# Two transformer layers with routed experts: normalisation moved into the attention before it, q/k rows stored and loaded in pieces, expert results written to the output by indirect stores

## The chip, the cores and the metric

One core of one Trainium2 chip runs the whole program. The metric is the device time of one execution in microseconds (us). The runs of the kernel before gave 1449.5, 1451.27 and 1451.54 us, median 1451.27.

## The reference, cut to what matters

The input x has 2048 tokens of 128 values. Inputs and output are fp32.

```python
x = x + attn(layernorm(x))              # layer one
x = x + ffn(layernorm(x))               # layer two, below
def attn(x):        # 16 heads of 8
    q, k, v = proj(wq, bq), proj(wk, bk), proj(wv, bv)
    idx_scores = relu((x @ wqi.T + bqi) @ (x[:, :A] @ wki.T + bki).T)   # A = 2048 - 64
    _, top_idx = top_k(idx_scores, 64)  # each query sees its 64 best keys ...
    # ... and those of the last 64 keys that are not ahead of it; softmax over both together
    return out @ wo.T + bo
def ffn(x):
    x = x + msa(layernorm(x, ln1_w, ln1_b))     # full attention, 16 heads of 8
    x = x + moe(layernorm(x, ln2_w, ln2_b))
    return x
def moe(x):         # 8 experts, 128 -> 512 -> 128
    logits = x @ gate_w + gate_b
    one_hot = one_hot(argmax(logits))   # one expert for each token
    return sum over experts of one_hot * (gelu(x @ w1[e]) @ w2[e])
```

The second layer's attention is over all 2048 tokens, without a mask. Its input is y = layernorm(x); since `ffn` adds its residuals to y, the final result is x + y + expert output.

## The kernel before, in words

Tokens lie on the 128 partitions in 16 tiles (`x`, tile t holds tokens 128t to 128t+127; `y` is a second array of the same shape, laid over `tie`). Work goes in groups of four tiles, 512 tokens. The program has one instruction list for each engine, written out by hand, with semaphores between them; there is no planner.

1. **Prologue(a)**, a = 0 and 1 for the two attentions (L698 on TensorE, L1083 on VectorE): for each group, tokens are normalised and transposed, q, k and v projected, and q and k split into three bf16 parts (high, middle, low) whose sum is the fp32 value. VectorE writes the low parts last (L1127, L1129). After four groups `store_parts` (L394) stores six rows of K parts and six of Q parts to DRAM, 12 stores of 128 partitions x 4 KB; `load_k` (L401) reads K back, arranged as the operand `KA` (48 rows for each of two halves, all heads); `load_q` (L425) reads q for a group, one half of the heads at a time. VectorE meanwhile takes a bound of each row's scores (L1144) and splits it into parts; `store_shifts` (L417) transposes these with a DMA (L419), stores them in eight pieces (L422) and `load_q` reads them as three more rows of `QA` (L444). SyncE's queue issues all of these in the written order: K, q, then the shifts.
2. **Attention 0** (four groups of 64 steps): TensorE computes scores, ScalarE the exponentials, TensorE the weighted values; VectorE selects the top 64 of each row of the next group (L1177 to L1205). A group's outputs are transposed, divided, projected and added as residual (`tail_...`, L1285 to L1309) during the first 8 steps of the next group. VectorE copies outputs at steps 17, 33 and 49 and at the end.
3. **Between the layers** (L1368 to L1374): BN statistics of the last four tiles, aggregates of all 16, the inverse deviation as a power on GpSimd (L586, 16 columns) with one Newton step of four small operations on VectorE (L1061 to L1064), normalisation of 16 tiles into y, the statistics of y again (16 + 16 instructions), another power and Newton step.
4. **Attention 1**: as attention 0 without mask and selection; three score blocks of 512 columns for each exponential (L656). Expert weights are loaded behind the shifts (L509), and a DRAM array `sorted_tokens` is cleared.
5. **Gate and routing** (L1380 to L1435): GpSimd adds y to x (L583), statistics and power as above, 16 tiles normalised, transposed, turned (ScalarE, L666) and multiplied with the gate matrix (L982). A short chain on VectorE finds each token's expert and its place among the slots: 24 slot tiles of 128 places, each belonging to one expert.
6. **Experts**: GpSimd scatters 16 tiles of tokens to `sorted_tokens` with indirect DMAs (L599), SyncE loads them (L522), and for each of 24 slot tiles TensorE, ScalarE and VectorE compute the two layers; VectorE copies the expert's weights for each tile (L1442, L1449) and the result (L1460). Results are stored to `sorted_results` (L526), gathered by 16 indirect DMAs (L603), added to x (L1466) and stored in four pieces (L529).

## Time and profile before

| | |
|---|---|
| median of the runs | 1451.27 us (1449.5 to 1451.54) |
| the profiled execution, own time | 1451.51 us |
| its span | 1449.4 us |
| granted clock, mean | 0.91 of 2.4 GHz |
| busy: TensorE / ScalarE / VectorE / GpSimd | 1187.5 / 1024.6 / 502.8 / 58.8 us |

The stages by the trace, in us from the span's start: loads and statistics to 17, first prologue to 70, selection for the first group to about 150, attention 0 to 724, between the layers to 744, second prologue to 832, attention 1 to 1322, gate and routing to 1348, scatter and load to 1373, experts to 1422, gather and result to 1449.4. "Idle" of an engine is the time before an instruction in which it did nothing, with what ended it behind an arrow. Times of DMAs stand from issue to landing. A row of stretches has the stretch, its length, the busy time of TensorE, its weight loads, VectorE, ScalarE and GpSimd, the granted clock (1.00 is 2.4 GHz, 0.50 is 1.2 GHz), the busy share of the DMA engines and GB/s. On SyncE's queue a DMA's row is its issue, which lasts longer when the DMA engines are full.

### The profile page before, as it was taken

The numbers are of one execution on the slowest core, as the hardware profiler recorded it, in microseconds if no ns is written. First come the engines' busy times: TensorE is split into PE (matmuls) and PEld (weight loads), VectorE is DVE, ScalarE is ACT, GpSimd is POOL, SyncE is SP. The second block draws the span as 40 slices with busy tenths as digits, with TensorE's granted clock in tenths as the row PEclk, the third lists the DMA queues.
The fourth block names the chain that finished last, engine by engine and source line by source line (L and its number), as shares of the span: only waits on it lengthen the run. The fifth ranks groups of instructions, "written<-read, shape, count | busy, mean of one in ns | idle before, by whom it ended". The sixth has DMA issues, their size and how long they took to land.

```text
span 1449.4 us, 27424 instructions
## 1 busy us (share of the span) xinstructions
PE 1187.5 (82%) x11383; PEld 330.7 (23%) x11384; DVE 502.8 (35%) x2077; ACT 1024.6 (71%) x972; POOL 58.8 (4%) x66
## 2 busy tenths in 40 slices
PE   4742799999999999999836099999999999995192
PEld 2310122222222222222222011121111112113192
DVE  5899287338733872100167000010000001003251
ACT  2300688978897879899622099999999998992051
POOL 2100000000000000000010000000000000002404
PEclk9955799999999999999969589999999999997596
DMA  1482102001210020000005750000000000000212
GB/s 49 175 117 41 29 16 43 17 14 17 43 17 14 16 43 17 14 2 2 1 1 194 107 155 12 1 12 12 1 12 1 12 12 1 1 1 0 73 31 73
DMA packets 72226, 50.70 MB, mean 35 GB/s; under 512 B 40534, under 2 KB 65942, under 8 KB 72086
## 3 DMA queue, kind: packets, MB, share of 16 engines
q1 hardware_dynamic: 71062, 46.68, 14.4%
q0 software_dynamic: 1024, 2.10, 0.5%
q8 instruction: 94, 1.54, 0.4%
q14 instruction: 46, 0.38, 0.1%
HBM read 21.57 MB, written 18.22 MB: 27 GB/s over the span
## 4 chain that ended last, share of the span: by engine, by line
PE 60%; issue 12%; DVE 9%; ACT 9%; DMA 4%; POOL 3%; SPq 2%; POOLq 0%; DVEq 0%; ACTq 0%
PE Po L863 26%; PE SX L840 17%; ACT Pb L656 9%; PE SX L849 6%; PE Po L767 3%; DVE cand L1190 2%; DMA OT<-OT 2%; PE SX L1008 2%; SPq L400 2%; PE Po L1018 1%; PE Po L875 1%; POOL sorted_tokens L599 1%; POOL QA L603 1%; DMA q_rows<-Mq 1%; DVE sw L1177 1%
## 5 line engine op out<-in xcount | busy, mean ns | idle before, releaser
L656 ACT ACTIVATE Pb<-SX 128x1024 f32<-128x1024 f32 (+1 forms) x854 | 958.2, 1207 | 236.0 <-PE SX L849 160.3
L863 PE MATMUL Po<-Pb,VA 128*9 128x512 f32 x4096 | 537.6, 597 | 6.6 <-DVE OT L1290 4.3
L840 PE MATMUL SX<-QA,KA 51*128 51x512 bf16 x2048 | 406.5, 387 | 58.7 <-DMA QA<-shift_rows 33.0
L1290 DVE COPY OT<-Po 128x512 f32<-128x512 f32 x32 | 22.1, 691 | 649.9 <-PE Po L863 649.5
L840 PEld LDWEIGHTS SX<-QA,KA 51*128 51x128 bf16 x2048 | 94.4, 93 | 541.4 <-ACT Pb L656 433.8
L1190 DVE MAX8 cand<-sw 128x8 f32<-128x32 f32 x1024 | 122.7, 196 | 2.2
L849 PE MATMUL SX<-MT,masking 32*32 32x512 bf16 x4096 | 112.9, 388 | 0.8 <-issue 0.8
L863 PEld LDWEIGHTS Po<-Pb,VA 128*9 128x9 f32 x4096 | 61.3, 88 | 173.8 <-issue 161.2
L1177 DVE SCALAR_TENSOR_TENSOR sw<-Po,tie 128x512 f32<-128x512 f32 x48 | 33.2, 691 | 65.7 <-PE Po L767 65.6
L767 PE MATMUL Po<-kiT,qiT 64*128 64x512 f32 x96 | 53.9, 641 | 0.0
L849 PEld LDWEIGHTS SX<-MT,masking 32*32 32x32 bf16 x4096 | 35.5, 88 | 75.0 <-issue 75.0
L767 PE MATMUL SX<-kiT,qiT 64*128 64x512 f32 x32 | 27.6, 972 | 27.2 <-DVE sw L1177 26.7
L673 ACT ACTIVATE attT<-SX,colb 128x128 f32<-128x128 f32 x24 | 10.9, 457 | 45.2 <-PE SX L1000 45.2
L586 POOL TENSOR_TENSOR rs<-ve,mhalf 128x16 f32<-128x16 f32 x4 | 11.7, 2916 | 696.2 <-DVE ve L1058 696.0
L695 PE MATMUL SX<-ident,att 128*128 128x128 f32 x32 | 6.4, 332 | 38.8 <-issue 21.0
L1198 DVE MAX8 top<-cand 128x8 f32<-128x64 f32 (+3 forms) x112 | 36.7, 328 | 3.7
L1203 DVE TENSOR_SCALAR_CACHE_REDUCE Mq<-sw,top 128x2048 bf16<-128x2048 f32 x16 | 37.5, 2346 | 0.6
L1199 DVE MATCH_REPLACE8 cand<-top,cand 128x64 f32<-128x64 f32 (+3 forms) x112 | 34.7, 310 | 0.0
L1000 PE MATMUL SX<-ident,KA 128*128 128x128 f32 x24 | 6.8, 294 | 28.2 <-DMA KA<-sorted_tokens 28.2
L617 ACT ACTIVATE xT<-SX,colb 128x512 f32<-128x512 f32 x4 | 3.1, 772 | 34.4 <-PE SX L695 34.4
L875 PE MATMUL Po<-ident,OT 128*128 128x128 f32 x128 | 21.4, 292 | 6.9 <-DVE att L1296 5.3
L1008 PE MATMUL SX<-attT,KA 128*128 128x128 f32 x192 | 26.8, 285 | 0.3 <-ACT attT L673 0.3
(176 smaller groups left out, 614.2 us busy)
## 6 DMA issues: line engine op xcount, KB each, us to landing
KA<-k_rows SPq DMA_DIRECT2D x4, 1536.0 KB
QA<-q_rows SPq DMA_DIRECT2D x32, 192.0 KB
k_rows<-Ks SPq DMA_DIRECT2D x10, 512.0 KB, 4.8
q_rows<-Qs SPq DMA_DIRECT2D x10, 512.0 KB, 5.1
MT<-in_w SPq DMA_DIRECT2D x16, 256.0 KB, 5.8
sorted_tokens<-Mq SPq DMA_DIRECT2D x1, 1536.0 KB, 10.0
KA<-sorted_tokens SPq DMA_DIRECT2D x4, 384.0 KB, 5.2
sorted_results<-KA SPq DMA_DIRECT2D x4, 384.0 KB, 2.7
```

The source lines that it names most:

```text
L656: nc.scalar.activation(Pb[:, u % WRING:u % WRING + w, :], SX[:, u % RING:u % RING + w, :], ACT.Exp).then_inc(s_exp, 1)
L767: mm(index_bank(t, c)[:, 0:CHUNK], qiT[:, t * P:(t + 1) * P], kiT[:, c * CHUNK:(c + 1) * CHUNK], start=True, stop=True).then_inc(s_idx_ps, 1)
L840: last = mm(SX[:, u % RING, :], KA[rows, j, kt * P:(kt + 1) * P], QA[rows, j, :], start=True, stop=a == 1, skip_group_check=True)
L849: last = mm(SX[KEY_BLOCK * b:KEY_BLOCK * (b + 1), (4 * m + R) % RING, :], masking[rows, rows], MT[rows, g % 2, BLOCKS * g4 + b, :], start= ...
L863: last = mm(Po[32 * R:32 * R + VW, 0, :], VA[:, BLOCKS * g4 + rr, 4 * hq + R, :], Pb[:, (4 * m + R) % WRING, :], start=(r == 0), stop=(r = ...
L875: last = nc.tensor.transpose(Mi[:, i * P:(i + 1) * P], OT[:, i // 2, i % 2, tt * P:(tt + 1) * P], ident[:, :])
L1008: last = mm(Sp[:, j % 2, c * P:(c + 1) * P], w1s[:, j % 2, c * P:(c + 1) * P], xsT[:, j % 2, :], start=True, stop=True)
L1177: return v.scalar_tensor_tensor(out=sw[:, cols], in0=bank[:, 0:CHUNK], scalar=0.0, in1=tie[:, cols], op0=ALU.max, op1=ALU.add)
L1190: last = v.max(cand[:, 8 * at:8 * at + 8], sw[:, c * CHUNK + n:(c + 1) * CHUNK:CHUNK_STRIPES])
L1198: link(v.max(top8[:, :], best))
L1199: link(v.match_replace(best, top8[:, :], best, TAKEN))
L1203: link(v.tensor_scalar(Mq[:, t % 2, :], sw[:, :], top8[:, 7:8], None, ALU.is_lt, ALU.add, accum_out=masked_keys[:, t:t + 1]))
```

## The change

- `x` and `y` become the two halves of one array `xy` (tile by tile side by side); `tie` is laid over y.
- `store_parts` stores each group of 512 tokens when its parts are ready: 48 stores of 128 KB instead of 12 of 512 KB. K is loaded in four pieces by heads, with a semaphore for the first and one for the rest; in the second layer the order on SyncE's queue becomes first piece of K, first half of q, shifts, the rest.
- Statistics and normalisation of tiles 0 to 11 are done at the beginning of the last group of each attention; only the last four tiles stay behind the last residual. The second layer norm's moments of y are worked out from those of x. The addition of y to x goes from GpSimd to VectorE, the gate's turning copy from ScalarE to VectorE, and the gate of tiles 0 to 11 into steps 20 to 30 of attention 1's last group.
- Rows of `sorted_tokens` hold x + y and the gate's input together (1 KB). The residual half is loaded into `ys`, to which VectorE adds an expert's result. Token numbers are scattered into `slot_tokens` (16 indirect DMAs of 4 bytes a row), read back, and the 24 slot tiles are stored from `ys` to `out` by indirect DMAs; places without a token hold a number beyond the bound and are dropped. `sorted_results`, the gathers, the last additions and the four stores go.

```diff
+EARLY = TILES - TPG
+GATE_STEPS = tuple(20 + 4 * g for g in range(GROUPS - 1))
...
+        xy = sb("xy", [P, TILES, 2, D], F32)
+        x = xy[:, :, 0, :]
+        y = xy[:, :, 1, :]
+        tie = y
...
+                for g in range(GROUPS):
+                    cols = slice(g * QG, (g + 1) * QG)
+                    for part, slots, dram, ready, done in ((Ks, K_PART, kd_[a], s_ks, s_kd),
+                                                           (Qs, Q_PART, qd[a], s_qs, s_qd)):
+                        sp.wait_ge(ready, GROUPS * a + g + 1)
+                        for slot in range(SLOTS):
+                            src = part[:, slots[slot], cols] if slots[slot] < 2 else Lo[:, int(part is Ks), cols]
+                            sp.dma_start(dram[:, slot, cols], src).then_inc(done, 16)
+
...
+            def load_k(a, hq):
+                sp.wait_ge(s_kd, ROW_STORES * (a + 1))
                 if a:
-                    sp.wait_ge(s_qk, LUNITS)
+                    sp.wait_ge(s_qk, LUNITS - (QUADS - 1 - hq) * (GUNITS // QUADS))
+                js = slice(2 * hq, 2 * hq + 2)
-                    sp.dma_start(KA[64 * hx:64 * hx + KQ, :, :], rows[hx]).then_inc(s_ka, 16)
+                    sp.dma_start(KA[64 * hx:64 * hx + KQ, js, :], rows[hx][:, js, :]).then_inc(s_ka[min(hq, 1)], 16)
...
+            load_k(1, 0)
+            load_q(GROUPS, 0, shifts=False)
             store_shifts(1)
             sp.wait_ge(s_flag, 2)
             fine = sp.value_load(fli[0:1, GROUPS:GROUPS + 1], min_val=0, max_val=1)
             with sp.If(fine == 0):
                 sp.wait_ge(s_md, SHIFT_STORES * 2)
                 careful(1, list(range(GROUPS)), care[GROUPS])
-            for hh in range(PASSES):
-                load_q(GROUPS, hh, rows=False)
+            load_q(GROUPS, 0, rows=False)
+            load_k(1, 1)
+            load_q(GROUPS, 1)
+            for hq in range(2, QUADS):
+                load_k(1, hq)
...
+            slots = xs_rows.rearrange("(j p) (a d) -> p j a d", p=P, a=2)
+            for a, dst, done in ((1, xs, s_x), (0, ys, s_xr)):
+                for i in range(LOADS):
+                    js = slice(i * TPL, (i + 1) * TPL)
+                    sp.dma_start(dst[:, js, :], slots[:, js, a, :]).then_inc(done[i], 16)
+            sp.wait_ge(s_ids, 16 * TILES)
+            sp.dma_start(slot_token[:, :], slot_rows.rearrange("(p j) o -> p (j o)", p=P)).then_inc(s_slot, 16)
+            sp.wait_ge(s_out, 16 * SLOT_TILES)
...
+            def guess(n, first, last):
                 pool.wait_ge(s_var, n + 1)
-                nc.gpsimd.tensor_tensor(rs[:, :], ve[:, :], mhalf[:, :], ALU.pow).then_inc(s_pow, 1)
+                nc.gpsimd.tensor_tensor(rs[:, first:last], ve[:, first:last], mhalf[:, first:last], ALU.pow
+                                        ).then_inc(s_pow, 1)
...
+            guess(1, 0, EARLY)
+            guess(2, 0, EARLY)
+            guess(3, EARLY, TILES)
+            guess(4, EARLY, TILES)
...
-                nc.gpsimd.indirect_dma_start(xs_rows, bass.IndirectOffsetOnAxis(place_i[:, t:t + 1], 0), y[:, t, :],
-                                             None).then_inc(s_scat, 16)
-            pool.wait_ge(s_yst, 16 * LOADS)
+                nc.gpsimd.indirect_dma_start(xs_rows, bass.IndirectOffsetOnAxis(place_i[:, t:t + 1], 0),
+                                             xy[:, t, :, :].rearrange("p a d -> p (a d)"), None).then_inc(s_scat, 16)
+            pool.wait_ge(s_place, 3)
             for t in range(TILES):
-                nc.gpsimd.indirect_dma_start(gathered[:, t, :], None, ys_rows,
-                                             bass.IndirectOffsetOnAxis(place_i[:, t:t + 1], 0)
-                                             ).then_inc(s_gat[t // TPG], 16)
+                nc.gpsimd.indirect_dma_start(slot_rows, bass.IndirectOffsetOnAxis(row_i[:, t:t + 1], 0),
+                                             token[:, t:t + 1], None).then_inc(s_ids, 16)
+            pool.wait_ge(s_slot, 16)
+            for j in range(SLOT_TILES):
+                pool.wait_ge(s_ys, j + 1)
+                nc.gpsimd.indirect_dma_start(out.rearrange("b s d -> (b s) d"),
+                                             bass.IndirectOffsetOnAxis(slot_token[:, j:j + 1], 0), ys[:, j, :], None,
+                                             bounds_check=S - 1, oob_is_err=False).then_inc(s_out, 16)
...
+                if g == 0 and s % QSTEPS == 0 and units[0] == 0:
+                    pe.wait_ge(s_ka[min(hq, 1)], 32 * (QUADS - 1) * (a + 1) if hq else 32 * (a + 2))
...
+            def gate_transpose(g):
+                pe.wait_ge(s_xg, 2 * GROUPS + g + 1)
+                if g:
+                    pe.wait_ge(s_lg, g)
+                else:
+                    pe.wait_ge(s_res, 2 * GROUPS - 1)
+                for tt in range(TPG):
+                    last = nc.tensor.transpose(Mi[:, tt * P:(tt + 1) * P], y[:, g * TPG + tt, :], ident[:, :])
+                last.then_inc(s_xt_ps, 1)
+
+            def gate_scores(g):
+                pe.wait_ge(s_xT, 2 * GROUPS + g + 1)
+                for tt in range(TPG):
+                    t = g * TPG + tt
+                    last = mm(Mi[:, tt * E:(tt + 1) * E], xT[:, t * P:(t + 1) * P], gw[:, :], start=True, stop=True)
+                last.then_inc(s_g_ps, 1)
...
+                        if u % 4 == 3 and G == 2 * GROUPS - 1:
+                            if s in GATE_STEPS:
+                                gate_transpose(GATE_STEPS.index(s))
+                            if s - 2 in GATE_STEPS:
+                                gate_scores(GATE_STEPS.index(s - 2))
...
+            def inverse_deviations(n, first, last, meanwhile=None):
+
+                part = slice(first, last)
+                v.tensor_scalar(ve[:, part], mv[:, part, 1], EPS, None, ALU.add).then_inc(s_var, 1)
+                if meanwhile:
+                    meanwhile()
                 dve.wait_ge(s_var, n + 1)
                 dve.wait_ge(s_pow, n + 1)
+                link(v.tensor_tensor(rt[:, part], rs[:, part], rs[:, part], ALU.mult))
+                link(v.tensor_tensor(rt[:, part], rt[:, part], ve[:, part], ALU.mult))
+                link(v.tensor_scalar(rt[:, part], rt[:, part], -0.5, 1.5, ALU.mult, ALU.add))
+                link(v.tensor_tensor(rs[:, part], rs[:, part], rt[:, part], ALU.mult))
+
+            def moments_of_normalised(first, last):
+
+                part = slice(first, last)
+                link(v.tensor_tensor(rt[:, part], rs[:, part], rs[:, part], ALU.mult))
+                link(v.tensor_tensor(mv[:, part, 1], mv[:, part, 1], rt[:, part], ALU.mult))
+                link(v.memset(mv[:, part, 0], 0.0))
+
+            def second_layer_input(n, first, last):
+
+                moments(first, last)
+                inverse_deviations(n, first, last)
+                for t in range(first, last):
+                    done = normalise(y[:, t, :], x, t)
+                link(done)
+                moments_of_normalised(first, last)
+                inverse_deviations(n + 1, first, last)
+
+            def add_residual(first, last):
+
+                link(v.tensor_tensor(x[:, first:last, :], x[:, first:last, :], y[:, first:last, :], ALU.add))
+
+            def router_input(n, first, last):
+
+                moments(first, last)
+                inverse_deviations(n, first, last, lambda: add_residual(first, last))
+                for t in range(first, last):
+                    done = normalise(y[:, t, :], y, t)
+                    if t % TPG == TPG - 1:
+                        done.then_inc(s_xg, 1)
+
+            def router_turned(g):
+
+                dve.wait_ge(s_xt_ps, 2 * GROUPS + g + 1)
+                v.tensor_scalar(xT[:, g * QG:(g + 1) * QG], Mi, colb[:, 6:7], colb[:, 7:8], ALU.mult, ALU.add
+                                ).then_inc(s_xT, 1)
+
+            def router_scores(g):
+
+                dve.wait_ge(s_g_ps, g + 1)
+                v.tensor_tensor(lg[:, g * TPG:(g + 1) * TPG, :],
+                                Mi[:, 0:TPG * E].rearrange("p (t e) -> p t e", e=E),
+                                gb[:, :].unsqueeze(1).to_broadcast([P, TPG, E]), ALU.add).then_inc(s_lg, 1)
...
+                    if g == GROUPS - 1:
+                        if a == 0:
+                            second_layer_input(1, 0, EARLY)
+                        else:
+                            dve.wait_ge(s_qd, 2 * ROW_STORES)
+                            dve.wait_ge(s_kd, 2 * ROW_STORES)
+                            router_input(5, 0, EARLY)
                     for s in range(GSTEPS):
+                        if G == 2 * GROUPS - 1:
+                            if s in GATE_STEPS:
+                                router_turned(GATE_STEPS.index(s))
+                            if s - 2 in GATE_STEPS:
+                                router_scores(GATE_STEPS.index(s - 2))
...
-            statistics(x, 1, TILES - TPG)
-            for t in range(TILES):
-                last = normalise(y[:, t, :], x, t)
-            link(last)
-            statistics(y, 2)
+            statistics(x, EARLY)
+            second_layer_input(3, EARLY, TILES)
             prologue(1, y)
             fine = dve.value_load(fli[0:1, GROUPS:GROUPS + 1], min_val=0, max_val=1)
             with dve.If(fine == 0):
                 careful(1, list(range(GROUPS)), care[GROUPS])
             attention(1)
             dve.wait_ge(s_res, 2 * GROUPS)
-            statistics(y, 3, TILES - TPG)
-            dve.wait_ge(s_rc, 8)
-            for g in range(GROUPS):
-                for t in range(g * TPG, (g + 1) * TPG):
-                    last = normalise(y[:, t, :], y, t)
-                last.then_inc(s_xg, 1)
+            statistics(y, EARLY)
+            router_input(6, EARLY, TILES)
+            router_turned(GROUPS - 1)
+            router_scores(GROUPS - 1)
...
+            link(v.tensor_scalar(row_f[:, :], place_f[:, :], 1.0 / P, None, ALU.mult))
+            link(v.tensor_tensor(begun_by, row_f[:, :].unsqueeze(2).to_broadcast([P, TILES, SLOT_TILES]),
+                                 slot[:, :].unsqueeze(1).to_broadcast([P, TILES, SLOT_TILES]), ALU.is_ge))
+            link(v.tensor_reduce(row_f[:, :], begun_by, AX_X, ALU.add))
+            back = float(SLOT_TILES * P - 1)
+            link(v.tensor_scalar(row_f[:, :], row_f[:, :], -back, back, ALU.mult, ALU.add))
+            link(v.scalar_tensor_tensor(out=row_f[:, :], in0=place_f[:, :], scalar=float(SLOT_TILES), in1=row_f[:, :],
+                                        op0=ALU.mult, op1=ALU.add))
+            v.tensor_copy(row_i[:, :], row_f[:, :]).then_inc(s_place, 1)
...
-                v.tensor_copy(ys[:, j, :], Po[:, j % 2, 0:D]).then_inc(s_ys, 1)
+                if j % TPL == 0:
+                    dve.wait_ge(s_xr[j // TPL], 16)
+                v.tensor_tensor(ys[:, j, :], ys[:, j, :], Po[:, j % 2, 0:D], ALU.add).then_inc(s_ys, 1)
...
-                dve.wait_ge(s_gat[g], 16 * TPG)
-                part = x[:, g * TPG:(g + 1) * TPG, :]
-                v.tensor_tensor(part, part, gathered[:, g * TPG:(g + 1) * TPG, :], ALU.add).then_inc(s_fin, 1)
```

Here `rs`, `ve` and `mv` hold inverse deviation, variance and moments of each tile; the lines of the Newton step that go differ from the new ones only in taking all 16 columns.

## Rows read from the trace of the kernel before

**Rows 1.** The page: chain that ended last, shares by engine.
```profile
PE 60%; issue 12%; DVE 9%; ACT 9%; DMA 4%; POOL 3%; SPq 2%; POOLq 0%; DVEq 0%; ACTq 0%
```

**Rows 2.** VectorE in order of time, between layers (start, length, engine, line).
```profile
724.53 0.87 DVE L1053 BATCH_NORM_STATS2 st<-x 128x6 f32<-128x128 f32 x4
725.44 1.17 DVE L1056 BATCH_NORM_AGGREGATE mv<-st 128x2 f32<-128x6 f32 x16
...
729.91 0.18 DVE L1061 TENSOR_TENSOR rt<-rs 128x16 f32<-128x16 f32 x1 [3.10 <-POOL rs L586]
...
743.59 1.12 DVE L1067 TENSOR_SCALAR att<-tie,mv,rs 128x128 f32<-128x128 f32 x4
```

**Rows 3.** TensorE in order of time, second attention begins.
```profile
832.37 1.46 PE L840 MATMUL SX<-QA,KA 51*128 51x512 bf16 x6 [33.03 <-DMA QA<-shift_rows]
```

**Rows 4.** The chain of waits in order of time (start, length, what).
```profile
787.75 7.27 DMA q_rows<-Mq
...
796.85 26.89 DMA OT<-OT
...
1367.21 2.21 DMA sorted_tokens<-tie,Mq
```

**Rows 5.** VectorE in order of time, after the second attention.
```profile
1322.54 0.87 DVE L1053 BATCH_NORM_STATS2 st<-tie 128x6 f32<-128x128 f32 x4
...
1340.04 0.29 DVE L1392 TENSOR_TENSOR Mq<-SX,gb 128x128 f32<-128x128 f32 x1 [4.63 <-PE SX L982]
```

**Rows 6.** VectorE in order of time, a weight copy, first and last expert result.
```profile
1349.54 0.44 DVE L1442 COPY KA<-MT 128x512 f32 x1 [0.78 <-DVE Mq L1435]
...
1378.83 0.29 DVE L1460 COPY KA<-Po 128x128 f32<-128x128 f32 x1 [1.80 <-PE Po L1018]
...
1421.44 0.29 DVE L1460 COPY KA<-Po 128x128 f32<-128x128 f32 x1 [0.66 <-PE Po L1018]
```

**Rows 7.** SyncE's queue in order of time, the first prologue.
```profile
3.47 0.43 SPq L391 DMA_DIRECT2D w_k<-in_wkT  x1
...
60.05 6.32 SPq L400 DMA_DIRECT2D q_rows<-Qs  x5
```

**Rows 8.** Stretches: busy time of the engines, granted clock, DMA share, GB/s.
```profile
784.00:786.00 2.00, 1.73 (x8) 0.53 (x8) 1.74 (x4) 0.00 (x0) 0.00 (x0) 1.00 1.03 406
...
810.00:812.00 2.00, 0.00 (x0) 0.00 (x0) 0.00 (x0) 0.00 (x0) 0.00 (x0) 0.50 0.97 135
...
4.00:6.00 2.00, 0.00 (x0) 0.00 (x0) 1.71 (x10) 0.00 (x0) 0.76 (x3) 1.00 1.04 299
```

**Rows 9.** VectorE in order of time, the second prologue.
```profile
755.93 0.67 DVE L1129 TENSOR_TENSOR Mq<-Pb,Ks 128x512 bf16<-128x512 f32 x1
...
775.34 0.67 DVE L1129 TENSOR_TENSOR Mq<-Pb,Ks 128x512 bf16<-128x512 f32 x1
...
795.46 0.42 DVE L1081 TENSOR_TENSOR OT<-ok,OT 128x256 bf16<-128x256 f32 x1
```

**Rows 10.** VectorE in order of time, the first prologue.
```profile
31.16 0.67 DVE L1129 TENSOR_TENSOR Mq<-Pb,Ks 128x512 bf16<-128x512 f32 x1
...
71.57 0.69 DVE L1177 SCALAR_TENSOR_TENSOR sw<-SX,tie 128x512 f32<-128x512 f32 x1 [1.53 <-DMA q_rows<-Mq]
```

**Rows 11.** GpSimd in order of time, constants, first two scatters.
```profile
795.51 0.15 POOL L565 MEMSET Mq<- 128x64 f32 x1
...
1348.01 1.22 POOL L599 DMA_INDIRECT sorted_tokens<-tie,Mq  x1 [17.90 <-DVE Mq L1428]
1349.53 0.96 POOL L599 DMA_INDIRECT sorted_tokens<-tie,Mq  x1 [0.30 <-issue]
```

**Rows 12.** DMA issues of the page: destination, source, queue, count, us to landing.
```profile
MT<-Mq SPq DMA_TRANSPOSE x16, 4.3
```

**Rows 13.** ScalarE and TensorE in order of time, tail in attention 1.
```profile
957.04 1.45 ACT L656 ACTIVATE Pb<-SX 128x1536 f32<-128x1536 f32 x1 [0.85 <-PE SX L840]
...
955.99 0.66 PE L875 MATMUL Po<-ident,OT 128*128 128x128 f32 x4
```

220 lines of the change are left out of this document (95 added, 125 removed).

## The prediction

> **What bounds the kernel now.** I read the chain of waits first. It spends 60% of the span on TensorE and 12% on "issue" [rows 1]; read in order of time it shows stretches in which no compute engine has work, and those are what this change touches. There are four. After the first layer's attention VectorE works through statistics alone for 19.1 us, from 724.53 to 743.59 [rows 2]. Before the second attention TensorE stands still from 799 to 832.37 [rows 3], and the longest piece there is one DMA transposition of 26.89 us [rows 4]. After the second attention the gate's input is prepared for 17.5 us, from 1322.54 to 1340.04 [rows 5]. And after the last expert tile is copied at 1421.73 [rows 6] another 27.7 us pass to the end of the span at 1449.4, in storing sorted results, 16 gathers and four stores.
>
> The sum is made against the profiled execution's own time, 1451.51 us (span 1449.4 and 2.1 around it), 0.2 above the median of the runs shown.
>
> **Part 1, q and k rows stored per group of 512 tokens (48 stores of 128 KB instead of 12 of 512 KB).** Today five whole stores take 6.32 us of the queue, 1.26 each, while the DMA engines are full at 406 GB/s [rows 7, 8]: 1.26 us is the transfer, not the issue. The nearest row for an issue of 128 short rows that nothing throttles is 0.43 us, 0.47 with the gap behind it [rows 7]. Packets shrink from 4 KB to 1 KB; with 512-byte packets the loads at the start still ran at 299 GB/s [rows 8], so 1.5 MB of a group need 3.7 to 5.1 us, less than 12 x 0.47 = 5.6 us of issuing. A group of the prologue lasts 6 to 9 us (first group done 755.93 + 0.67, last 775.34 + 0.67, three groups between [rows 9]), so no backlog builds. In the first prologue the stores end near 60 + 3 us, and VectorE's wait of 1.53 us on them before the first scan [rows 10] goes: **-1.5** (0 if they last as long as before). The four-fold loads of K behind it feed attention 85 us later; hidden.
>
> **Part 2, normalisation ahead (transition between the layers).** For 12 of the 16 tiles it moves into group 3 of attention 0, about 11 us of VectorE work between the tail of the group before and the next output copy (step 17); TensorE sets that stretch and VectorE idles there, so it costs nothing while done within some 7 us of slack. What stays behind the last residual: four BN statistics 0.91, four aggregates 4/16 of 1.17 = 0.33, variance 0.2, power, four Newton steps 0.84, four normalisations 1.16, three small operations 0.63 for the moments worked out instead of measured, variance 0.2, power, Newton 0.94: 5.2 us and two powers (durations of [rows 2]). GpSimd's power on 16 columns holds VectorE up 3.10 us [rows 2]. For 4 columns no row exists: a quarter, 0.75, if it goes by columns; 3.1 if it is all fixed. A small memset on that engine takes 0.15 us [rows 11], so little of it is fixed; I take 1.3 with its hand-over. 5.2 + 2.6 = 7.8 against 19.1: **-11.3** (-7.7 to -12.3).
>
> **Part 3, K and q of the second layer in pieces, transposition in front.** VectorE has the shift parts ready at 795.88 [rows 9], but their transposition queues behind 3 MB of K and 0.75 MB of q, which move at 135 GB/s with the engines' share at 0.97 [rows 8]: 28 us, as long as the transposition took, so it waits for them. Now only a quarter of K and half of q (1.125 MB, 8.5 us) are ahead. Their stores are issued by 776.0 + 5.7 = 781.7 and landed by 784 to 787 instead of 795.02 [rows 4], the loads are through by 793 to 795.6, and the transposition finds empty queues. The mask transpositions, 512 KB, land in 4.3 us [rows 12]; this one is 192 KB. Small transfers need about 2.2 [rows 4], so 2.2 to 4.3; I take 3.3. From its landing (823.74) to the first matmul (832.37) it is 8.6 us of shift stores and loads [rows 3, 4], unchanged. So 795.9 + 0.1 + 3.3 + 8.6 = 807.9: **-24.5** (-21, if a backlog of loads takes 3 us, to -25.6). The rest of K and q, 2.6 MB, 20 us at that rate, must land before step 16, that is 64 score blocks or 21 exponentials of 1.4 us = 30 us after the start (the first ones slower, at the 1.2 GHz level). 10 us of cover; expert weights queue behind and are wanted 500 us later. If that cover is gone, each us late costs one.
>
> **Part 4, the gate inside the last attention group.** VectorE's share is hidden (8 us from step 9, next copy at step 17; the residual addition leaves GpSimd). TensorE gets six insertions, steps 20 to 30: three times four transposes, 0.66 [rows 13], and three times eight small matmuls, about 0.5. ScalarE and TensorE are almost balanced there: insertions of this size in the tails held ScalarE up 0.3 to 0.85 us each, the first 0.85 [rows 13]. These stand two steps apart, so half is absorbed: **+1.5** (0 to +3.5). Behind the last residual there remain: statistics 0.91 + 0.33 + 0.2, power 1.3, Newton 0.84, four normalisations 1.16, transposes at the low clock 1.4, turning copy 0.9 (a 512-column copy is 0.69 [rows 10]), matmuls 1.0, addition and two conversions 0.6: 8.6 against 17.5, **-8.9** (-7 to -9.3). The routing chain after it keeps its length.
>
> **Part 5, the end.** The 16 scatters of tokens carry 1 KB instead of 512 B a row; descriptors stay 128 each, so I keep 1.263 us apiece ((1367.21 - 1349.53)/14 [rows 4, 11]). The first load stays as it is; the residual loads queue behind it, 1.5 MB more, first needed at 1378.8; nil to +1. Then GpSimd has a new serial chain. Sixteen scatters of token numbers: 1368.5 + 16 x 1.263 = 1388.7, landed by 1389.7; load of the table 2.0; first result scatter at 1391.8. The results come from 1379.12 to 1421.73, one in 1.85 us [rows 6]; 24 scatters need 1.263 each, so GpSimd starts seven tiles late and catches up at the last: 1391.8 + 23 x 1.263 = 1420.9, but tile 23 is ready at 1421.73 and the issue before it ends at 1422.1. Landing 2.3 (2.21 for the scatter [rows 4]): 1424.4 against 1449.4, less 0.4 for the two extra queue steps: **-24.6**. There is only 1.2 us of slack in this chain: token writes of four bytes that land late, a bounds check that lengthens an issue by 0.1, either goes into the end. -18 to -25.5.
>
> Can VectorE's copies delay GpSimd's issues? From 1349.54 on four copies of 512 columns (the first stands in [rows 6]) run almost without a gap under the scatter of 1349.53, and it takes 0.96 us [rows 11], like those under which VectorE idles; so I charge nothing. The Trainium skill ("SBUF — State Buffer", under "SBUF: two separate sides", the box on the "DVE blocks DMA" trap) says otherwise: while VectorE runs an fp32 copy from SBUF to SBUF, GpSimd cannot write the descriptors of its DMAs. By that rule the copies of the expert loop would hold the chain up, as rival B has it; the row does not agree.
>
> Sum: 1.5 + 11.3 + 24.5 - 1.5 + 8.9 + 24.6 = 69.3; 1451.5 - 69.3 = **1382 us**.
>
> **Rivals.**
> A. GpSimd sets the end. The first scatter, which met small VectorE operations, took 1.22 us instead of 0.96 [rows 11]. With 0.26 more from 1376 on: ten token scatters and 23 result scatters 33 x 0.26 = 8.6 us, less the slack: 1390. For: the new arithmetic on VectorE runs under the scatters, and the expert loop is full of it. Against: the scatter under copies was not longer.
> B. VectorE's copies shut GpSimd out for the whole expert loop: six token scatters by 1376, and the other 34 issues after 1421.7: 1421.7 + 34 x 1.263 + 4.5 + 2 = 1471, a tail 46 longer than forecast: 1429. Against: [rows 6, 11].
> C. The transposition is slow by itself, not queued, 26.9 us also with empty queues: part 3 falls to -1, 1406. Against: the bytes moved during it are just K and q, and 4.3 us for the larger mask transposition.
> D. Slower than before: the short stores cost the queue as much as long ones or more. Place: 48 stores per prologue, beginning at 31.8 and 756.6 [rows 9, 10]. With p us each the first scan starts at 31.8 + 48p + 5 instead of 71.57, and TensorE at 756.6 - 11.3 + 48p + 5 + 8.5 + 3.3 + 8.6 instead of 832.4; with the other parts (-32.0) the change is 96p - 128.5: slower from p = 1.34 us. At 1.26, the long store's own time, 1444; at 1.45, 1462. For: only that no quarter store is in the trace. Against: 0.43 us, also for 128 rows.
>
> **From here to the numbers.** Forecast 72% (its own range 1373 to 1392 from the bounds above), A 12%, B 4%, C 4%, D 3%, and 5% for what no row shows (a wait in the new order, a slower strided tile). Range at 8 in 10: 1371 to 1400; it leaves out B, C, D and little more. What a measurement can tell from no change is 0.2%, 3 us. Faster 0.95, same 0.01, slower 0.04 (D's upper part and half of the unknown).
>
> **What would show it.** Stores of 0.4 to 0.5 us on the queue, done 6 us after the last group (else D). The shift transposition at 3 to 4.5 us, the first score matmul of layer two some 12 us after the parts (else C). GpSimd's power on 4 columns near 1 us. In ScalarE's exponentials of the last group, gaps of 0.3 to 0.7 us at steps 20 to 30, and none at step 16 of its first group. In the expert loop GpSimd issues 1.26 us apart, results scattered from about 13 us after the first was ready, the last issue within 1 us of the last result (else A or B). The forecast fails if the chain of waits at the end runs through GpSimd for more than a few us, or if a new wait stands where TensorE starts the second attention.

## The result: 1390 us instead of 1451, and the profile after

The changed kernel ran at a median of 1389.97 us (1387.02 to 1392.31, 4 runs) beside 1451.4 us for the kernel before: a ratio of 0.957, 95% interval 0.956 to 0.959. The forecast was 1382. The profiled execution took 1392.31 us, span 1390.6; the kernel before had 1449.4, so the traces differ by 58.8 us where the sum of the steps said 69.3. The rest of this section finds out where those 10.5 us are.

The ledger below takes one marked instruction after the other, and at each the time before minus the time after. This lead grows where a step gains, and shrinks where one costs.

| up to this point | before | after | lead | gained in the stage | forecast |
|---|---|---|---|---|---|
| first scan (VectorE) | 71.57 | 70.27 | 1.3 | 1.3 | 1.5 |
| first statistics behind layer 1's last residual | 724.53 | 723.74 | 0.8 | -0.5 | 0 |
| first tile normalised for the second prologue | 743.59 | 731.16 | 12.4 | 11.6 | 11.3 |
| shift parts ready | 795.88 | 782.53 | 13.4 | 0.9 | 0 |
| first matmul of attention 1 | 832.37 | 796.23 | 36.1 | 22.8 | 24.5 |
| first statistics behind its last residual | 1322.54 | 1291.52 | 31.0 | -5.1 | -1.5 |
| all gate scores ready | 1340.37 | 1301.06 | 39.3 | 8.3 | 8.9 |
| first expert result | 1378.83 | 1340.74 | 38.1 | -1.2 | 0 |
| last expert result | 1421.44 | 1383.30 | 38.1 | 0.0 | 0 |
| end of the span | 1449.4 | 1390.6 | 58.8 | 20.7 | 24.6 |

Three stages hold nearly all of the miss: attention 1, the end, and the way to attention 1. First the step that came out as foreseen. VectorE between the layers, in order of time (start, length, engine, line; in brackets the idle time before and what ended it), which answers [rows 2]:

```profile
723.74 0.87 DVE L1090 BATCH_NORM_STATS2 st<-xy 128x6 f32<-128x128 f32 x4
724.65 0.38 DVE L1096 BATCH_NORM_AGGREGATE mv<-st 128x2 f32<-128x6 f32 x4
...
726.42 0.17 DVE L1107 TENSOR_TENSOR rt<-rs 128x4 f32<-128x4 f32 x1 [1.19 <-POOL rs L578]
...
730.25 0.17 DVE L1107 TENSOR_TENSOR rt<-rs 128x4 f32<-128x4 f32 x1 [1.19 <-POOL rs L578]
...
731.16 1.11 DVE L1156 TENSOR_SCALAR att<-xy,mv,rs 128x128 f32<-128x128 f32 x4
```

Four tiles instead of sixteen stand behind the last residual, and GpSimd's power on 4 columns holds VectorE up 1.19 us each time instead of 3.10. The stretch is 7.4 us; the forecast was 7.8.

The way to attention 1, from the chain of waits in order of time, which answers [rows 3, 4]:

```profile
782.56 2.75 DMA OT<-OT
785.32 0.63 SPq L437
...
788.55 1.39 SPq L437
...
790.62 3.46 DMA shift_rows<-OT
794.10 0.31 SPq L459
...
794.46 1.63 DMA QA<-shift_rows
796.09 0.14 issue
796.23 1.06 PE SX L864 x4
```

The transposition that took 26.89 us takes 2.75. But from its landing at 785.31 to the first matmul it is 10.9 us, and it was 8.6. One of the eight shift stores takes 1.39 us to issue instead of 0.60, and the last one 3.46 us to land; in the kernel before that landing was 2.02.

Attention 1's last group, ScalarE in order of time:

```profile
1172.61 27.59 ACT L684 ACTIVATE Pb<-SX 128x1536 f32<-128x1536 f32 x20 [1.22 <-PE SX L864]
1201.35 4.14 ACT L684 ACTIVATE Pb<-SX 128x1536 f32<-128x1536 f32 x3 [1.15 <-PE SX L864]
1205.73 4.27 ACT L684 ACTIVATE Pb<-SX 128x1536 f32<-128x1536 f32 x3 [0.24 <-PE SX L864]
1210.38 2.96 ACT L684 ACTIVATE Pb<-SX 128x1536 f32<-128x1536 f32 x2 [0.37 <-PE SX L864]
1214.09 4.13 ACT L684 ACTIVATE Pb<-SX 128x1536 f32<-128x1536 f32 x3 [0.75 <-PE SX L864]
1218.87 6.96 ACT L684 ACTIVATE Pb<-SX 128x1536 f32<-128x1536 f32 x5 [0.64 <-PE SX L864]
```

Before, the 36 exponentials of this stretch followed each other without one gap:

```profile
1207.76 48.87 ACT L656 ACTIVATE Pb<-SX 128x1536 f32<-128x1536 f32 x36 [1.22 <-PE SX L840]
```

Now they are broken where the gate's transposes and products stand in TensorE's order. On TensorE, one insertion of either kind:

```profile
1199.94 1.06 PE L960 MATMUL Po<-gw,xT 128*128 128x8 f32 x8
...
1204.69 0.65 PE L953 MATMUL Po<-ident,xy 128*128 128x128 f32 x4
```

And the end. First GpSimd in order of time, then its own instructions and SyncE's at the program's end (line, form, length in ns, start). A drain is the instruction with which an engine closes its part of the program; here GpSimd's is still running when SyncE's has ended. This is the part that no step of the forecast names:

```profile
1353.13 1.17 POOL L631 DMA_INDIRECT out<-KA,Mq  x1 [3.84 <-DVE KA L1570]
...
1383.42 0.98 POOL L631 DMA_INDIRECT out<-KA,Mq  x1 [0.80 <-DVE KA L1570]
1384.71 0.98 POOL L631 DMA_INDIRECT out<-KA,Mq  x1 [0.30 <-issue]
...
L110 POOLq EVENT_SEMAPHORE  x2: 17/17/17, 1390.4 to 1390.5; - x2
...
L110 POOLq DRAIN  x1: 6187/6187/6187, 1384.2 to 1384.2; - x1
...
L110 SPq DRAIN  x1: 13/13/13, 1387.0 to 1387.0; - x1
```

The first result goes out at 1353.13, 12.1 us after it was ready (forecast: 13). The last issue begins 1.1 us after the last result, where the sign named beforehand was within 1 us, and ends at 1385.69, 2.1 us after it. SyncE has seen all scatters land when it drains, at 1387.0. Everybody then waits for GpSimd, whose drain ends at 1384.2 + 6.19 = 1390.4, 4.7 us behind its last issue. The page's chain of waits by engine, beside [rows 1], hides it: it counts only the 1.54 us from 1384.15 to the end of the last issue as POOLq, and that rounds to 0%:

```profile
PE 61%; issue 17%; DVE 11%; ACT 7%; POOL 2%; DMA 2%; SPq 0%; POOLq 0%; DVEq 0%; ACTq 0%
```

DMA's share on the chain fell from 4% to 2%: the transposition takes 2.75 us of it instead of 26.89.

### The profile page after: what moved, and what is told of

Its sections match the earlier page's. It is cut to its first block, busy times and chain, and to the rows that moved or that the text cites. A ratio compares the mean times of both kernels' runs of the same rounds, so it can differ in the third digit from the quotient of the medians.

```text
span 1390.6 us, 27573 instructions
## 1 busy us (share of the span) xinstructions
PE 1188.4 (85%) x11383; PEld 330.9 (24%) x11384; DVE 505.3 (36%) x2077; ACT 1022.7 (74%) x968; POOL 81.9 (6%) x94
## 4 chain that ended last, share of the span: by engine, by line
PE 61%; issue 17%; DVE 11%; ACT 7%; POOL 2%; DMA 2%; SPq 0%; POOLq 0%; DVEq 0%; ACTq 0%
PE Po L887 25%; PE SX L864 16%; ACT Pb L684 7%; PE SX L873 7%; PE Po L789 3%; DVE cand L1280 3%; PE SX L1045 2%; PE Po L1055 1%; PE Po L899 1%; PE SX L772 1%; POOL sorted_tokens L622 1%; DVE sw L1266 1%; DVE cand L1289 1%; DVE top L1288 1%; DVE Mq L1293 1%
## 5 line engine op out<-in xcount | busy, mean ns | idle before, releaser
L578 POOL TENSOR_TENSOR rs<-ve,mhalf 128x12 f32<-128x12 f32 (+2 forms) x7 | 14.6, 2084 | 1200.4 <-DVE ve L1102 1200.4
L696 ACT ACTIVATE attT<-SX,colb 128x128 f32<-128x128 f32 x24 | 10.9, 457 | 64.9 <-PE SX L1037 64.9
L1266 DVE SCALAR_TENSOR_TENSOR sw<-Po,xy 128x512 f32<-128x512 f32 x48 | 33.2, 692 | 66.2 <-PE Po L789 63.0
L1385 DVE RECIPROCAL rec<-Po 128x16 f32<-128x16 f32 x32 | 8.2, 258 | 51.3 <-PE Po L899 51.3
## 6 DMA issues: line engine op xcount, KB each, us to landing
sorted_tokens<-Mq SPq DMA_DIRECT2D x2, 1536.0 KB, 11.6
```

The source lines that it names most:

```text
L1266: return v.scalar_tensor_tensor(out=sw[:, cols].rearrange("p (b n) -> p b n", n=P), in0=bank[:, 0:CHUNK].rearrange("p (b n) -> p b n", n=P ...
```

## The experiments

**1. The changed kernel again**, as a yardstick beside the next three.

> The changed kernel once more, for a second profile and as the partner of the other runs. Median 1387 to 1392 us. If the 10.9 us from the landing of the second shift transposition to the first matmul (8.6 before) is a matter of the new order, it comes again; if it is scatter of one execution, it lies between 8.6 and 11. GpSimd's closing drain ends the span again, 4 to 5 us behind the end of the last issue.

Measured: 1389.51 us (1388.68 to 1390.91), ratio 0.957 (0.955 to 0.959). The same pattern stands in its trace: transposition 2.75 us, one shift store issued in 1.13, the last landing after 3.37, GpSimd's drain of 6.19 us that ends the span. So these are no accidents of one profile.

**2. The gate of tiles 0 to 11 behind the last residual** (its normalisation stays early).

```diff
-GATE_STEPS = tuple(20 + 4 * g for g in range(GROUPS - 1))
+GATE_STEPS = ()
...
-            gate_transpose(GROUPS - 1)
-            gate_scores(GROUPS - 1)
+            for g in range(GROUPS):
+                gate_transpose(g)
+                gate_scores(g)
...
```

> The gate's transposes and products of tiles 0 to 11 go from steps 20 to 30 of the last attention group behind the last residual; all else as in the changed kernel. Theory: the six insertions cost ScalarE 4.3 us, so the 36 exponentials that took 53.2 us take 48.9 again, and three more rounds of the gate stand behind (3.5 to 4 us each): 1389 - 4.3 + 11 = 1396. Rival: the 4.3 us have another cause (strided tiles, the later clock) and stay: 1400.

Measured: 1396.74 us (1393.94 to 1399.08), ratio 0.9625 (0.960 to 0.965), 7 us slower than the changed kernel. ScalarE in order of time in the last group:

```profile
1167.88 48.87 ACT L684 ACTIVATE Pb<-SX 128x1536 f32<-128x1536 f32 x36 [1.22 <-PE SX L864]
1217.04 52.99 ACT L684 ACTIVATE Pb<-SX 128x1536 f32<-128x1536 f32 x40 [0.29 <-PE SX L864]
```

Its 76 exponentials take 102.15 us from first to last (1167.88 to 1270.03); the changed kernel needs 106.36 (1172.61 to 1278.97). The insertions cost 4.2 us. Moving the gate early is still right: late, it costs 4.2 + 7 = 11 us in the open by the medians, and 10.5 by the two traces, from the first statistics behind the last residual to the end of the span (109.55 against 99.08 us).

**3. The old end** (scatters of 512-byte rows, sorted results stored, 16 gathers, last additions, four stores; all else as changed). Two of its lines:

```diff
-                v.tensor_tensor(ys[:, j, :], ys[:, j, :], Po[:, j % 2, 0:D], ALU.add).then_inc(s_ys, 1)
+                v.tensor_copy(ys[:, j, :], Po[:, j % 2, 0:D]).then_inc(s_ys, 1)
...
-                nc.gpsimd.indirect_dma_start(out.rearrange("b s d -> (b s) d"),
+                nc.gpsimd.indirect_dma_start(gathered[:, t, :], None, ys_rows,
...
```

> The end as in the kernel before (512-byte scatters, results stored sorted, 16 gathers, addition, four stores), all else as in the changed kernel. Theory: 27.7 us behind the last result instead of 7.0, and the experts begin 1.1 us earlier: 20 us slower than the changed kernel, 1409. Rival: the new end saves what was forecast, 24.6, and the rest was lost elsewhere: 1414.

Measured: 1411.94 us (1409.79 to 1412.8), ratio 0.972 (0.970 to 0.974): the new end is worth 22.4 us of the median, between the expected 20 and the rival's 24.6. In the traces, from the first statistics behind the last residual to the end of the span, it is worth 20.9 us (119.95 against 99.08), which goes with the expected 20. GpSimd and SyncE at this kernel's end:

```profile
L110 POOLq DRAIN  x1: 17860/17860/17860, 1390.3 to 1390.3; - x1
...
L110 SPq DRAIN  x1: 13/13/13, 1410.0 to 1410.0; - x1
```

GpSimd's drain is over at 1390.3 + 17.9 = 1408.2, and SyncE arrives at 1410.0 with the output stores. (A drain's record begins well before the last issue, so its length says little; its end says much.) In the old end the same drain is hidden behind the last additions and stores. The new end has nothing behind the last scatter, so the drain comes to light.

**4. No scatter for the last four results.**

```diff
-            sp.wait_ge(s_out, 16 * SLOT_TILES)
+            sp.wait_ge(s_out, 16 * (SLOT_TILES - 4))
...
-            for j in range(SLOT_TILES):
+            for j in range(SLOT_TILES - 4):
                 pool.wait_ge(s_ys, j + 1)
```

> Leaves out the scatters of the last four slot tiles' results to the output; all else as in the changed kernel. Theory: the span ends with GpSimd's drain, 4.7 us behind the end of its last issue, whatever that issue is: last issue ends about 1379.7, drain at 1384.4, span 1384.5, 6 us shorter. Rival: the drain waits for the other engines' end or is a fixed end of the program after all of them: ends 7 us behind the last result as before, no change in time. Second rival: its length goes with the number of issues, 24 to 20: 0.8 us shorter still.

Measured: 1382.68 us (1381.96 to 1385.59), ratio 0.953 (0.950 to 0.955), 6.8 us less than experiment 1. GpSimd's last issue, its drain, and VectorE's last result in this trace:

```profile
1374.54 1.09 POOL L631 DMA_INDIRECT out<-KA,Mq  x1 [0.51 <-issue]
...
L110 POOLq DRAIN  x1: 5630/5630/5630, 1374.3 to 1374.3; - x1
```
```profile
1379.99 0.29 DVE L1570 TENSOR_TENSOR KA<-KA,Po 128x128 f32<-128x128 f32 x1 [0.67 <-PE Po L1055]
```

The drain now ends at 1379.9, 4.3 us behind the last issue (1375.63), though the experts work until 1380.3. It follows the last issue and not the program's end. Now it lies beside the experts, and the span ends 0.3 us after the last result. Whether the number of issues also counts, the second rival, is not settled: with 20 instead of 24 the drain ended 4.3 us behind the last one instead of 4.7. The 6.8 us are an upper bound of what the end can still give, as here four stores are left out; if the last results left by a queue without such a drain, they would still have to land, and the 3.5 us from 1387.0 to 1390.5 are what the drain alone costs.

**5. K and q whole and ahead of the shifts**, as before, with the short stores kept.

```diff
-            load_k(1, 0)
-            load_q(GROUPS, 0, shifts=False)
+            for hq in range(QUADS):
+                load_k(1, hq)
+            for hh in range(PASSES):
+                load_q(GROUPS, hh, shifts=False)
             store_shifts(1)
```

> In the second layer all of K and both halves of q are issued ahead of the shift transposition again (order of the kernel before); stores per group, loads in pieces. Theory: the transposition, issued at 782.5, waits until 3.75 MB are through at 170 GB/s from 769 on, 22 us, so it lands near 792 to 797 instead of 785.3: 7 to 12 us slower than the changed kernel. Rival C of the prediction (the transposition is slow by itself): already at odds with 2.75 us, would give no change. Rival: the store pieces alone bring all of it (no change).

Measured: 1398.41 us (1396.47 to 1399.78), ratio 0.9646 (0.963 to 0.966); the four kernels of experiments 5 to 8 ran beside a kernel before of 1449.18 us, where the changed kernel's ratio of 0.957 stands for 1386.9. So the order is worth 11.5 us by the medians. In the traces attention 1 begins at 803.14, against 796.23, 793.68 and 795.20 in the three profiles of the changed kernel (its own, experiment 1 and experiment 9), which is 6.9 to 9.5 us. From the chain of waits:

```profile
782.00 11.60 DMA OT<-OT
...
798.97 2.03 DMA shift_rows<-OT
```

**6. Long stores** (12 a prologue), with the new order kept.

```diff
-                for g in range(GROUPS):
...
-                            sp.dma_start(dram[:, slot, cols], src).then_inc(done, 16)
+                for part, slots, dram, done in ((Ks, K_PART, kd_[a], s_kd), (Qs, Q_PART, qd[a], s_qd)):
+                    sp.wait_ge(s_ks if part is Ks else s_qs, GROUPS * (a + 1))
+                    for slot in range(SLOTS):
+                        src = part[:, slots[slot], :] if slots[slot] < 2 else Lo[:, int(part is Ks), :]
+                        sp.dma_start(dram[:, slot, :], src).then_inc(done, 16)
```

> q and k rows stored in 12 whole stores after the fourth group again, in both prologues; pieces of K and the order of loads as in the changed kernel. Theory: first scan 1.3 us later; in the second layer the stores run from 763 to 778, loads of 1.1 MB until 788, the transposition is issued behind them on the queue and lands near 790 instead of 785.3: together 5 to 8 us slower. Rival: the order alone frees the transposition, stores cost nothing: 1.3 us slower.

Measured: 1394.1 us (1393.55 to 1395.21), ratio 0.9623 (0.961 to 0.964), 7.2 us slower than the changed kernel. The chain of waits:

```profile
775.50 7.15 DMA q_rows<-Mq
...
783.50 5.59 DMA OT<-OT
```

Both old habits lengthen the same wait. With long stores the q rows land at 782.65, the loads are issued only then, and the transposition meets them: 5.59 us. With whole K in front but short stores it is 11.60, and with both, in the kernel before, 26.89. So either edit alone takes most of that wait, and the second adds only the rest, down to 2.75. In the traces the first scan begins at 71.57, as in the kernel before, 1.3 us later than in the changed kernel's profile, and attention 1 at 798.92, 2.7 to 5.2 us later than in its three profiles. The forecast had put this second effect of the stores into the order, in part 3.

**7. The gate in 24 single pieces** over steps 18 to 58.

```diff
-GATE_STEPS = tuple(20 + 4 * g for g in range(GROUPS - 1))
+GATE_STEPS = tuple(18 + 16 * g for g in range(GROUPS - 1))
...
-                            if s in GATE_STEPS:
-                                gate_transpose(GATE_STEPS.index(s))
+                            for g, first in enumerate(GATE_STEPS):
+                                if 0 <= s - first < TPG:
+                                    gate_transpose(g, (s - first,))
...
```

> The gate of tiles 0 to 11 in pieces of one tile: single transposes and single products at 24 of the steps 18 to 58 instead of six insertions of four. Theory: the insertions cost because each is longer than TensorE's lead (0.24 us in four exponentials); pieces of 0.17 us fit into it: 2 to 4 us faster than the changed kernel. Rival: TensorE has no slack to give and the cost is the inserted time itself, 3.4 us in either form: no change.

Measured: 1390.8 us (1390.38 to 1393.17), ratio 0.960 (0.958 to 0.961): no gain, and beside the changed kernel's 1386.9 rather a loss of 3.9, though the intervals of the two ratios overlap a little. The theory that small pieces fit into TensorE's lead over ScalarE fell. TensorE around a single transpose and around a single product:

```profile
1196.80 0.33 PE L954 MATMUL Po<-ident,xy 128*128 128x128 f32 x1
1197.06 0.39 PE L864 MATMUL SX<-QA,KA 51*128 51x512 bf16 x2
...
1202.68 0.39 PE L963 MATMUL Po<-gw,xT 128*128 128x8 f32 x2
1203.00 0.39 PE L864 MATMUL SX<-QA,KA 51*128 51x512 bf16 x2
```

The lengths of TensorE's records overlap, so the distance from one start to the next says what a piece costs: 0.26 us for the transpose and 0.32 for the product. In the changed kernel four transposes took 0.59 that way and four tiles' products 0.99, so 0.15 and 0.25 for a tile. The 76 exponentials take 107.9 us, 1.5 longer than in the changed kernel. TensorE has no lead to hide in there. Its steady round is four exponentials, 5.37 us in experiment 2's trace: four times three score blocks at 0.53 us (the last time 0.60), three times eight instructions of weighted values at 0.98, and then an idle time of 0.24 us.

**8. Half of the shift stores on ScalarE's queue.**

```diff
-                for t in range(P // H):
+                for t in range(0, P // H, 1 if a == 0 else 2):
...
+            for t in range(1, P // H, 2):
+                act.dma_start(md[1].rearrange("h s (u t q) -> t h (s u) q", t=P // H, q=P)[t],
+                              MT_parts[t * H:(t + 1) * H]).then_inc(s_md, 16)
```

> In the second layer four of the eight shift stores are issued from ScalarE's queue instead of SyncE's, all else as in the changed kernel. Theory: the path from the transposition to the first matmul is made of eight issues of 0.6 us and two landings, so it gets 2.4 us shorter: 2 to 3 us faster. Rival: the stores share the DMA engines or one descriptor generator and end together as before: no change.

Measured: 1388.25 us (1386.98 to 1389.46), ratio 0.958 (0.956 to 0.959): no change that can be told. From the chain of waits:

```profile
783.18 2.77 DMA OT<-OT
...
788.18 3.41 DMA shift_rows<-OT
...
793.76 1.06 PE SX L868 x4
```

From landing to first matmul it is 7.8 us instead of 10.9 (10.6 and 10.4 in experiments 1 and 9), so the stage did get shorter, in this one profile; its transposition happened to start 0.6 us later than in the changed kernel's profile. Over the ten profiles of kernels with early normalisation and short stores that start lies anywhere between 779.97 and 783.18, more than this stage gains. The 3.41 us landing stays with half of the issues on another queue, so it isn't the length of SyncE's queue.

**9 and 10. Only the transposes inside the group; the 24 products where TensorE waits anyway**, beside the changed kernel once more.

```diff
                             if s in GATE_STEPS:
                                 gate_transpose(GATE_STEPS.index(s))
-                            if s - 2 in GATE_STEPS:
-                                gate_scores(GATE_STEPS.index(s - 2))
...
-            pe.wait_ge(s_res, 2 * GROUPS)
             pe.wait_ge(s_exp, FIRST_EXP[2])
+            pe.wait_ge(s_xT, 3 * GROUPS - 1)
+            for t in range(EARLY):
+                last = mm(X[:, 0, t * E:(t + 1) * E], xT[:, t * P:(t + 1) * P], gw[:, :], start=True, stop=True)
+            last.then_inc(s_g_ps, GROUPS - 1)
+            pe.wait_ge(s_res, 2 * GROUPS)
             gate_transpose(GROUPS - 1)
```

> The changed kernel itself, beside the next one: 0.957 of before, 1387 to 1390 us. Its last group should again hold 4 us of delay from the gate's insertions, its span should end with GpSimd's drain 4.6 us after the last issue, and its last shift store should land after about 3.4 us.

> Of the gate of tiles 0 to 11 only the transposes (three times four, 0.65 us each time) stay inside the last group of attention 1; the 24 small products (1.06 us for eight on TensorE in the last group) go behind the group, where TensorE waits for VectorE's statistics for 6.0 us anyway, and their sum with the bias is taken in one operation while TensorE transposes the last four tiles. Theory: the products cost the delay, since they hold TensorE longer than ScalarE's lead: of the 4.2 us that the late gate gave back, the three insertions of transposes keep 1 to 1.5, the last group gives back 2.7 to 3.2 us, and the 24 products take 3.2 us at the high clock or 6 at the low one, inside the 6.0 us of waiting: ratio to the changed kernel 0.998, some 3 us faster. Rival: the delay comes from the number of places where TensorE's order is broken (two waits each), not from their length: six places gave 4.2, three give 2.1. Second rival: the products run at the low clock behind the group and end after VectorE's statistics: the gain is 1 us or less.

Measured: the changed kernel 1389.67 us (1388.06 to 1390.98), ratio 0.9575 (0.956 to 0.959); with the products behind 1387.91 (1384.99 to 1390.93), ratio 0.9558 (0.9545 to 0.957). The medians differ by 1.8 us with overlapping intervals, so the trace has to speak. ScalarE and then TensorE of the second, in order of time:

```profile
1172.86 31.78 ACT L684 ACTIVATE Pb<-SX 128x1536 f32<-128x1536 f32 x23 [1.22 <-PE SX L864]
1204.89 6.96 ACT L684 ACTIVATE Pb<-SX 128x1536 f32<-128x1536 f32 x5 [0.25 <-PE SX L864]
1212.26 10.85 ACT L684 ACTIVATE Pb<-SX 128x1536 f32<-128x1536 f32 x8 [0.41 <-PE SX L864]
1223.41 52.98 ACT L684 ACTIVATE Pb<-SX 128x1536 f32<-128x1536 f32 x40 [0.29 <-PE SX L864]
```
```profile
1288.05 5.13 PE L1018 MATMUL SX<-gw,xT 128*128 128x8 f32 x24
1294.12 1.09 PE L953 MATMUL Po<-ident,xy 128*128 128x128 f32 x4 [0.94 <-issue]
1296.11 1.88 PE L960 MATMUL Po<-gw,xT 128*128 128x8 f32 x8 [0.91 <-DVE xT L1147]
```

The 76 exponentials take 103.53 us; in the eight profiles of kernels with all six insertions of four they take 106.35 to 106.36, so a difference of this size is clear of noise. Of the 4.2 us the products cost 2.8, the transposes 1.4. The kind with the longer insertion (1.06 us against 0.65) costs more; the number of places, three of each kind, would give 2.1 for both. Behind the group the records show 5.13 us of products that end before the last four tiles are normalised, so they are free. This version is 2.8 us better in its stage; that it is faster as a whole is likely but not measured beyond its uncertainty.

## Why the prediction held, and where it missed

The size and the mechanisms of the gains held in the main, and so did their order, but for the end, which gained 20.7 us and not as much as part 3; the time was 8 us too low, inside the range. By its own steps:

- **Part 1, stores.** 1.3 us against 1.5. The quarter stores cost 0.45 to 0.48 us of the queue each, as taken from the load's row, but for one of 0.82 and one of 2.04 us among the 96; so rival D has no ground: its break-even was 1.34. SyncE's queue in order of time, first prologue and second:

```profile
34.91 2.42 SPq L413 DMA_DIRECT2D q_rows<-Qs  x5
...
766.02 2.42 SPq L413 DMA_DIRECT2D q_rows<-Qs  x5
```

- **Part 2.** 11.6 against 11.3; the power on 4 columns is 1.0 us, neither a full 3.1 nor a pure quarter, 0.75.
- **Part 3, pieces of K.** The transposition took 2.75 us where 3.3 was taken; rival C, slow by itself, is out. The rest of K and q came in time: from 808.58 on 40 exponentials follow each other without a gap. The step that failed is "8.6 us of shift stores and loads, unchanged": it measured 10.9. Copying a stretch of the old trace assumed that the queues around it stay as they were. The parts of the excess are known (0.8 us in one issue, 1.4 in the last landing), their cause is not. Where SyncE issues all eight, one issue took 1.04 to 1.59 us in every profile of the changed kernels and in none of the kernel before. The landing was 3.2 to 3.7 us in the changed kernel, its two repetitions and experiments 3, 4, 7, 8 and 10, and 2.02 to 2.03 in the kernel before and in experiments 2, 5 and 6. The late gate of experiment 2 has the changed kernel's SyncE program and yet 2.03, so neither the order nor the length of that queue explains it alone. No run was made for this alone, and it stays open.
- **Part 4, insertions.** The failed term, mis-sized: 1.5 us with a bound of 3.5, measured 4.2. Two numbers under it were off. The eight small products were guessed at 0.5 us because their output is small; they take 1.06, more than four whole transposes. The kernel before had a row of them: the products of all 16 tiles, 0.93 us for each four tiles at a granted clock of 0.93 in the stretch 1336:1340:

```profile
1336.21 3.73 PE L982 MATMUL SX<-gw,xT 128*128 128x8 f32 x32
```

And "half is absorbed" was wrong: the six insertions are 3 x (0.65 + 1.06) = 5.1 us of TensorE, of which ScalarE felt 4.2. The rest of the stage's loss is TensorE's clock: it rose to 2.4 GHz some 11 us after attention 1 began instead of 9, worth 0.9 us. In the profiles of the same program in experiments 1 and 9 it rose after some 8 us, so this can't be put down to the change.
- **Part 4, remainder.** 8.3 against 8.9: the products of the last four tiles took 1.88 us where 1.0 was taken, the same misjudged form at the low clock. The power took 1.38 us instead of 1.01, with VectorE's addition of the residual beside it.
- **Part 5, the end.** The chain of 16 + 16 + 24 issues ran as computed: token numbers 1.26 us apart, result scatters 1.29, caught up with the experts at the last tiles, where GpSimd waited for VectorE as often as not. The failed step is the last one: after the landing I charged nothing. GpSimd's drain is 3.5 us of the 3.9 us missed. It stood in the trace of before, ending at 1429.5 + 17.8 = 1447.3, and was passed over because SyncE was later:

```profile
L107 POOLq DRAIN  x1: 17840/17840/17840, 1429.5 to 1429.5; - x1
...
L107 SPq DRAIN  x1: 13/13/13, 1449.2 to 1449.2; - x1
```

- **Start of the experts**, forecast unchanged, came 1.2 us late. Half a microsecond of it is the last token scatter's landing and the first load, 2.40 and 4.21 us where they had taken 2.21 and 3.87; a row of the array now holds twice the bytes. One token scatter took 1.08 us instead of 0.96. The other half is TensorE's clock: from the first transpose of a token tile (1334.69, before 1373.35) to the first result it is 6.05 us instead of 5.48. The granted clock was still 0.50 in the stretch 1336:1338 and 0.55 in 1338:1340; in the kernel before it was 0.94 in 1377:1379. In experiment 3, with the old end, the same way took 6.76 us, so this half does not come from the new end; where it comes from, no run shows.

Rival A gave 1390 and the time is 1390, but not for its reason: of the 24 result scatters three had lengthened issues (1.17, 1.20 and 1.08 us), and GpSimd had caught up before the end. What ended the span was GpSimd all the same, by its drain. Rival B is out: the other 21 took 0.98 to 1.00 us. The Trainium skill ("SBUF — State Buffer", under "SBUF: two separate sides") says that VectorE's fp32 copies from SBUF to SBUF keep GpSimd from writing descriptors. The scatter of 1355.90 to 1356.88 in the changed kernel stood beside two such copies of 512 columns (1356.12 to 1356.54, and from 1356.84) and took 0.98 us, like the last one at 1384.71, when VectorE had no work left; so this trace does not agree. VectorE's copies were longer at a few places, up to 0.63 us instead of 0.42, off the path.

## What to carry to other kernels

When work is moved behind the last step of a program, read what each engine does after its last instruction, not only when its data lands; an engine's drain that was hidden can become the end. Before inserting work into a balanced stretch, take its time on the critical engine from a row of the same form, and count it whole: if the engine has no idle time there, put the work where the trace shows that engine waiting. And the gains of two edits that feed one wait do not add up: here either alone cut a transposition of 26.89 us to 11.60 or 5.59, and both together to 2.75, so give the gain to the wait and not to either edit.

## What the runs showed of the hardware that I had not expected

- GpSimd's drain at the end of the program ended 4.6 to 4.7 us behind its last indirect store, in nine profiles of kernels with the new end, and 4.3 in the one with four stores fewer, though SyncE had seen all stores landed by then; behind the last indirect gather of the kernel before it was 2.9 us.
- The gate's products for four tiles, eight fp32 matmul instructions with 8 output columns, took 1.06 us at 2.4 GHz and 1.88 at 1.2 GHz; four transposes with 128 columns took 0.65 and 1.09, hardly more for each instruction (0.16 against 0.13 us). Sixteen times fewer columns bought next to nothing.
- Cut into single pieces, the same transposes and products moved TensorE's next instruction by 0.26 and 0.32 us each, against 0.15 and 0.25 for a tile in an insertion of four.
- GpSimd's power took about 1.0 us for 4 columns, 2.3 for 12 and 2.9 for 16. With an addition of VectorE beside it whose operands both lie in `xy`, the 4 columns took 1.38 us (addition of 512 columns) and the 12 columns 3.70 (1536 columns), in the changed kernel's profile and in both repetitions.
